# A transformer block on eight cores: new orders of work on four engines

### Which function is being tuned?

```python
# _ln_c: over the channels; image x is (384, 32, 32), n = 1024 tokens
qkv = (tokens @ qkv_w + qkv_b).reshape(b, n, 3, NUM_HEADS, HEAD_DIM)
...
attn = jnp.einsum('bhnd,bhmd->bhnm', q * scale, k)
attn = attn + _relative_bias(h, w, mlp_w1, mlp_b1, mlp_w2, mlp_b2)[None]
attn = jax.nn.softmax(attn, axis=-1)
out = jnp.einsum('bhnm,bhmd->bhnd', attn, v)
out = out.transpose(0, 2, 1, 3).reshape(b, n, c)
out = out @ proj_w + proj_b
...
# z = wg - wg.mean(); Wb = sign(z), group by group (5 groups of rows)
# y = x @ Wb.T + b; y = clip(y * 128 / (max|y| + eps), ...)
h = _bitlinear(x, W1, b1)          # 384 -> 1536
h = jax.nn.gelu(h, approximate=False)
out = _bitlinear(h, W2, b2)        # 1536 -> 384
...
x = x + _L0_conv_ref(_ln_c(x), ...)
t = t + _L0_ffn_ref(_ln_t(t), ...)
```

### Which lines change?

The lists of steps of all four engines are written anew; the steps are the same, and no operation changes. On the DMA queue of SyncE the load of the projection weights (load_weights(2)) stands ahead of that of the second layer's weights (load_weights(1)). On ScalarE lift, which adds the projection bias to the image in three passes, moves from behind e2.0 to behind e3.7. The diff, cut:

```diff
 PE_ORDER = order("""
-    qkh0.0 qkh1.0 qkh0.1 qk0.0 qk1.0 qk0.1 m0.0 m0.1 m0.2 m0.3 v0 m0.4 m0.5 m0.6 m0.7 v1 ct0 m1.0 m1.1 v2 s0.0 s0.1
-    s0.2 s0.3 m1.2 qkh1.1 m1.3 qk1.1 v3 m1.4 s0.4 m1.5 pv0.0 m1.6 m1.7 pv0.2 s0.5 pv0.1 ct1 s0.6 m2.0 qkh0.2 m2.1
-    qk0.2 s0.7 pv0.3 pv0.5 s1.0 m2.2 pv0.4 s1.1 s1.2 m2.3 m2.4 pv0.6 s1.3 qkh1.2 m2.5 qk1.2 pv0.7 s1.4 pv1.0 m2.6
-    m2.7 s1.5 pv1.2 m3.0 pv1.1 s1.6 ct2 pv1.3 s1.7 m3.1 qkh0.3 m3.2 qk0.3 pv1.5 s2.0 pv1.4 m3.3 s2.1 s2.2 pv1.6 m3.4
-    rb0 m3.5 s2.3 qkh1.3 m3.6 qk1.3 pv1.7 pv2.0 m3.7 s2.4 m4.0 pv2.2 ct3 m4.1 m4.2 s2.5 pv2.1 s2.6 pv2.3 s2.7 m4.3
-    pv2.5 m4.4 pv2.4 s3.0 s3.1 s3.2 pv2.6 m4.5 s3.3 pv2.7 s3.4 m4.6 pv3.0 m4.7 s3.5 pv3.2 m5.0 rb1 pv3.1 ct4 s3.6
-    s3.7 pv3.3 m5.1 pv3.5 m5.2 s4.0 s4.1 pv3.4 s4.2 s4.3 pv3.6 s4.4 pv3.7 m5.3 pv4.0 gsum0 m5.4 m5.5 pv4.2 m5.6 s4.5
-    pv4.1 s4.6 pv4.3 m5.7 rb2 s4.7 ct5 pv4.5 m6.0 m6.1 pv4.4 m6.2 pv4.6 s5.0 s5.1 s5.2 m6.3 pv4.7 s5.3 lot0 m6.4
-    pv5.0 m6.5 lot1 m6.6 pv5.2 s5.4 m6.7 s5.5 lot2 pv5.1 m7.0 ct6 m7.1 pv5.3 lot3 rb3 lot4 s5.6 s5.7 pv5.5 m7.2 m7.3
...
+    qkh0.0 qkh1.0 qkh0.1 qk0.0 qk1.0 qk0.1 m0.0 v0 m0.1 v1 m0.2 m0.3 qkh1.1 m0.4 qk1.1 v2 m0.5 m0.6 m0.7 v3 ct0 m1.0
+    m1.1 m1.2 m1.3 m1.4 s0.0 s0.1 s0.2 s0.3 s0.4 m1.5 pv0.0 m1.6 m1.7 pv0.2 s0.5 m2.0 pv0.1 ct1 m2.1 pv0.3 m2.2 s0.6
+    qkh0.2 m2.3 qk0.2 pv0.5 s0.7 pv0.4 s1.0 s1.1 s1.2 m2.4 pv0.6 m2.5 pv0.7 m2.6 pv1.0 s1.3 s1.4 m2.7 pv1.2 m3.0
+    m3.1 pv1.1 ct2 m3.2 pv1.3 s1.5 s1.6 s1.7 qkh1.2 m3.3 qk1.2 qkh0.3 qk0.3 m3.4 s2.0 pv1.5 pv1.4 s2.1 m3.5 pv1.6
+    m3.6 s2.2 s2.3 qkh1.3 m3.7 qk1.3 pv1.7 s2.4 pv2.0 m4.0 ct3 s2.5 pv2.2 m4.1 m4.2 pv2.1 s2.6 pv2.3 s2.7 rb0 m4.3
+    pv2.5 m4.4 s3.0 pv2.4 s3.1 s3.2 m4.5 pv2.6 s3.3 pv2.7 m4.6 s3.4 m4.7 pv3.0 m5.0 s3.5 pv3.2 ct4 m5.1 pv3.1 s3.6
+    s3.7 pv3.3 m5.2 m5.3 pv3.5 m5.4 pv3.4 s4.0 s4.1 s4.2 pv3.6 m5.5 s4.3 rb1 s4.4 pv3.7 m5.6 pv4.0 gsum0 m5.7 s4.5
+    pv4.2 ct5 pv4.1 rb2 s4.6 s4.7 m6.0 pv4.3 pv4.5 m6.1 m6.2 pv4.4 s5.0 s5.1 s5.2 pv4.6 m6.3 s5.3 lot0 pv4.7 m6.4
+    pv5.0 m6.5 s5.4 m6.6 pv5.2 m6.7 lot1 s5.5 pv5.1 m7.0 s5.6 ct6 pv5.3 s5.7 pv5.5 lot2 m7.1 rb3 m7.2 pv5.4 lot3
...
 DVE_ORDER = order("""
-    qk0.0 qk1.0 m0.0 qk0.1 m0.1 m0.2 m0.3 v0 m0.4 m0.5 m0.6 m0.7 v1 m1.0 m1.1 v2 s0.0 s0.2 s0.3 m1.2 m1.3 qk1.1 v3
...
-    m4.3 m4.4 s3.0 s3.2 m4.5 s3.3 m4.6 m4.7 ot1 s3.5 m5.0 rb1 s3.6 s3.7 ot2 m5.1 m5.2 s4.0 s4.2 s4.3 rsum0 m5.3
-    gsum0 m5.4 m5.5 m5.6 s4.5 s4.6 m5.7 rb2 s4.7 m6.0 m6.1 m6.2 ot3 s5.0 s5.2 m6.3 s5.3 m6.4 m6.5 m6.6 m6.7 s5.5
...
+    qk0.0 qk1.0 qk0.1 m0.0 v0 m0.1 v1 m0.2 m0.3 m0.4 qk1.1 v2 m0.5 m0.6 m0.7 v3 m1.0 m1.1 m1.2 m1.3 m1.4 s0.0 s0.2
...
+    m4.3 m4.4 s3.0 ot1 s3.2 m4.5 s3.3 m4.6 m4.7 m5.0 s3.5 m5.1 s3.6 s3.7 m5.2 m5.3 m5.4 s4.0 s4.2 m5.5 s4.3 rb1
+    rsum0 m5.6 gsum0 m5.7 ot2 s4.5 rb2 s4.6 s4.7 m6.0 m6.1 m6.2 s5.0 s5.2 m6.3 s5.3 m6.4 m6.5 m6.6 m6.7 s5.5 ot3
...
 ACT_ORDER = order("""
-    qk0.0 qk1.0 qk0.1 ct0 s0.1 e0.0 e0.2 qk1.1 e0.3 s0.4 e0.1 ct1 e0.5 e0.6 qk0.2 e0.4 e0.7 s1.1 e1.0 e1.2 e1.1
-    qk1.2 s1.4 sums0 e1.3 e1.5 ct2 e1.4 qk0.3 e1.6 s2.1 e2.0 lift e1.7 e2.2 qk1.3 e2.3 s2.4 e2.1 ct3 e2.5 e2.4
-    parts0 e2.6 e2.7 s3.1 sums1 e3.0 s3.4 e3.2 e3.1 sums2 e3.3 ct4 parts1 e3.5 e3.4 e3.7 e3.6 s4.1 e4.2 e4.0 s4.4
-    sums3 e4.3 sign0.0 e4.1 sign0.1 sign0.2 sign0.3 sign0.4 sign0.5 e4.5 sign0.6 e4.4 ct5 sign0.7 e4.6 sign0.8 e4.7
...
+    qk0.0 qk1.0 qk0.1 qk1.1 ct0 s0.1 e0.0 s0.4 e0.2 e0.1 e0.3 e0.4 ct1 e0.5 qk0.2 e0.6 e0.7 s1.1 e1.0 e1.2 e1.1 s1.4
+    e1.3 ct2 e1.5 sums0 qk1.2 e1.4 qk0.3 e1.6 e1.7 s2.1 e2.0 e2.1 e2.2 qk1.3 sums1 s2.4 ct3 e2.3 e2.4 e2.5 e2.6 s3.1
+    e2.7 parts0 e3.0 e3.2 s3.4 e3.1 sums2 ct4 e3.3 e3.4 e3.5 e3.6 e3.7 lift s4.1 e4.0 e4.2 e4.3 parts1 s4.4 e4.1
+    sign0.0 sign0.1 sign0.2 sign0.3 ct5 sign0.4 e4.4 sign0.5 e4.5 sign0.6 sign0.7 sign0.8 sign0.9 sign0.10 sign0.11
...
 POOL_ORDER = order("""
-    s0.1 s0.4 s1.1 s1.4 s2.1 s2.4 s3.1 parts0 s3.4 fold0.0 fold0.1 fold0.2 s4.1 s4.4 parts1 s5.1 parts2 pads s5.4
-    fold1.0 fold1.1 fold1.2 s6.1 parts3 s6.4 parts4 split s7.1 parts5 parts6 s7.4 parts7 rest1.0.0 rest1.1.0""")
+    s0.1 s0.4 s1.1 s1.4 s2.1 s2.4 s3.1 parts0 s3.4 fold0.0 fold0.1 fold0.2 s4.1 pads s4.4 parts1 s5.1 s5.4 parts2
+    fold1.0 fold1.1 fold1.2 s6.1 parts3 s6.4 parts4 s7.1 split parts5 parts6 s7.4 parts7 rest1.0.0 rest1.1.0""")
...
@@ -483,8 +483,8 @@
         swap_heads(3)
         load_weights(0)
         next_bias(3)
+        load_weights(2)
         load_weights(1)
-        load_weights(2)
         for i, n in enumerate(OWN_OUTS):
```

More of the change, by code:

```diff
@@ L90 @@
-    pv2.5 m4.4 pv2.4 s3.0 s3.1 s3.2 pv2.6 m4.5 s3.3 pv2.7 s3.4 m4.6 pv3.0 m4.7 s3.5 pv3.2 m5.0 rb1 pv3.1 ct4 s3.6
-    s3.7 pv3.3 m5.1 pv3.5 m5.2 s4.0 s4.1 pv3.4 s4.2 s4.3 pv3.6 s4.4 pv3.7 m5.3 pv4.0 gsum0 m5.4 m5.5 pv4.2 m5.6 s4.5
-    pv4.1 s4.6 pv4.3 m5.7 rb2 s4.7 ct5 pv4.5 m6.0 m6.1 pv4.4 m6.2 pv4.6 s5.0 s5.1 s5.2 m6.3 pv4.7 s5.3 lot0 m6.4
-    pv5.0 m6.5 lot1 m6.6 pv5.2 s5.4 m6.7 s5.5 lot2 pv5.1 m7.0 ct6 m7.1 pv5.3 lot3 rb3 lot4 s5.6 s5.7 pv5.5 m7.2 m7.3
-    pv5.4 lot5 m7.4 pv5.6 s6.0 s6.1 s6.2 s6.3 s6.4 pv5.7 m7.5 pv6.0 pv6.2 gsum1 s6.5 m7.6 rb4 pv6.1 m7.7 pv6.3 s6.6
@@ L95 @@
[L95 to L98, removed]
-DVE_ORDER = order("""
-    qk0.0 qk1.0 m0.0 qk0.1 m0.1 m0.2 m0.3 v0 m0.4 m0.5 m0.6 m0.7 v1 m1.0 m1.1 v2 s0.0 s0.2 s0.3 m1.2 m1.3 qk1.1 v3
-    m1.4 m1.5 m1.6 m1.7 s0.5 s0.6 m2.0 m2.1 qk0.2 s0.7 s1.0 m2.2 s1.2 m2.3 m2.4 s1.3 m2.5 qk1.2 m2.6 m2.7 s1.5 m3.0
-    s1.6 s1.7 m3.1 m3.2 qk0.3 s2.0 m3.3 s2.2 ot0 m3.4 rb0 m3.5 m3.6 s2.3 qk1.3 m3.7 m4.0 m4.1 s2.5 m4.2 s2.6 s2.7
-    m4.3 m4.4 s3.0 s3.2 m4.5 s3.3 m4.6 m4.7 ot1 s3.5 m5.0 rb1 s3.6 s3.7 ot2 m5.1 m5.2 s4.0 s4.2 s4.3 rsum0 m5.3
-    gsum0 m5.4 m5.5 m5.6 s4.5 s4.6 m5.7 rb2 s4.7 m6.0 m6.1 m6.2 ot3 s5.0 s5.2 m6.3 s5.3 m6.4 m6.5 m6.6 m6.7 s5.5
[L106 to L110, removed]
@@ new lines @@
+    pv2.5 m4.4 s3.0 pv2.4 s3.1 s3.2 m4.5 pv2.6 s3.3 pv2.7 m4.6 s3.4 m4.7 pv3.0 m5.0 s3.5 pv3.2 ct4 m5.1 pv3.1 s3.6
+    s3.7 pv3.3 m5.2 m5.3 pv3.5 m5.4 pv3.4 s4.0 s4.1 s4.2 pv3.6 m5.5 s4.3 rb1 s4.4 pv3.7 m5.6 pv4.0 gsum0 m5.7 s4.5
+    pv4.2 ct5 pv4.1 rb2 s4.6 s4.7 m6.0 pv4.3 pv4.5 m6.1 m6.2 pv4.4 s5.0 s5.1 s5.2 pv4.6 m6.3 s5.3 lot0 pv4.7 m6.4
+    pv5.0 m6.5 s5.4 m6.6 pv5.2 m6.7 lot1 s5.5 pv5.1 m7.0 s5.6 ct6 pv5.3 s5.7 pv5.5 lot2 m7.1 rb3 m7.2 pv5.4 lot3
+    s6.0 s6.1 m7.3 pv5.6 m7.4 lot4 s6.2 pv5.7 lot5 m7.5 s6.3 s6.4 pv6.0 s6.5 pv6.2 gsum1 m7.6 pv6.1 m7.7 pv6.3 s6.6
@@ new lines @@
+    s6.7 ct7 pv6.5 rb4 pv6.4 pv6.6 pv6.7 s7.0 s7.1 s7.2 s7.3 rb5 s7.4 pv7.0 s7.5 rb6 pv7.2 pa0.0 s7.6 pv7.1 pa1.0
+    lot6 pa2.0 pb0.0 pb1.0 lot7 s7.7 pb2.0 pv7.3 pv7.5 lot8 lot9 mean1.0 pv7.4 pv7.6 pa0.1 pv7.7 var1.0 ot7 lot10
+    lot11 rb7 rstd1.0 pa1.1 pb0.1 pa2.1 pb1.1 pb2.1 fa0.0 fa1.0 mean1.1 fa2.0 fa3.0 fa4.0 fa5.0 var1.1 fa6.0 fa7.0
+    rstd1.1 fa8.0 fa9.0 fa10.0 fa11.0 fa0.1 fa1.1 fa2.1 fa3.1 fa4.1 fa5.1 fa6.1 fa7.1 fa8.1 fa9.1 fa10.1 fa11.1""")
+DVE_ORDER = order("""
+    qk0.0 qk1.0 qk0.1 m0.0 v0 m0.1 v1 m0.2 m0.3 m0.4 qk1.1 v2 m0.5 m0.6 m0.7 v3 m1.0 m1.1 m1.2 m1.3 m1.4 s0.0 s0.2
+    s0.3 m1.5 m1.6 m1.7 s0.5 m2.0 m2.1 m2.2 m2.3 s0.6 qk0.2 s0.7 s1.0 s1.2 m2.4 m2.5 m2.6 s1.3 m2.7 m3.0 m3.1 m3.2
+    s1.5 s1.6 s1.7 qk1.2 m3.3 m3.4 qk0.3 ot0 s2.0 m3.5 m3.6 s2.2 s2.3 m3.7 qk1.3 m4.0 s2.5 m4.1 m4.2 s2.6 s2.7 rb0
+    m4.3 m4.4 s3.0 ot1 s3.2 m4.5 s3.3 m4.6 m4.7 m5.0 s3.5 m5.1 s3.6 s3.7 m5.2 m5.3 m5.4 s4.0 s4.2 m5.5 s4.3 rb1
+    rsum0 m5.6 gsum0 m5.7 ot2 s4.5 rb2 s4.6 s4.7 m6.0 m6.1 m6.2 s5.0 s5.2 m6.3 s5.3 m6.4 m6.5 m6.6 m6.7 s5.5 ot3
+    m7.0 s5.6 s5.7 m7.1 rb3 m7.2 s6.0 m7.3 m7.4 s6.2 m7.5 s6.3 rsum1 ot4 s6.5 gsum1 m7.6 m7.7 s6.6 s6.7 split rb4
+    ot5 s7.0 s7.2 s7.3 rb5 ot6 s7.5 rb6 pa0.0 s7.6 pa1.0 pa2.0 pb0.0 pb1.0 s7.7 pb2.0 xs1.0 centre1.0.0 centre1.0.1
+    centre1.0.2 sq1.0 pa0.1 ot7 rstd1.0 rb7 norm1.0.0 norm1.0.1 norm1.0.2 pa1.1 rest1.0.1 pb0.1 rest1.0.2 pa2.1
+    pb1.1 pb2.1 xs1.1 centre1.1.0 centre1.1.1 centre1.1.2 sq1.1 fa0.0 fa1.0 rstd1.1 norm1.1.0 fa2.0 norm1.1.1
+    norm1.1.2 rest1.1.1 rest1.1.2 fa3.0 fa4.0 fa5.0 fa6.0 fa7.0 fa8.0 fa9.0 fa10.0 fa11.0 fa0.1 fa1.1 fa2.1 fa3.1
@@ L118 @@
[L118 to L122, removed]
@@ L123 @@
-    high1.1.0 high1.1.1 high1.1.2 fa8.0 fa9.0 fa10.0 fa11.0 fa0.1 fa1.1 fa2.1 fa3.1 fa4.1 fa5.1 fa6.1 fa7.1 fa8.1
-    fa9.1 fa10.1 fa11.1""")
+    qk0.0 qk1.0 qk0.1 qk1.1 ct0 s0.1 e0.0 s0.4 e0.2 e0.1 e0.3 e0.4 ct1 e0.5 qk0.2 e0.6 e0.7 s1.1 e1.0 e1.2 e1.1 s1.4
+    e1.3 ct2 e1.5 sums0 qk1.2 e1.4 qk0.3 e1.6 e1.7 s2.1 e2.0 e2.1 e2.2 qk1.3 sums1 s2.4 ct3 e2.3 e2.4 e2.5 e2.6 s3.1
+    e2.7 parts0 e3.0 e3.2 s3.4 e3.1 sums2 ct4 e3.3 e3.4 e3.5 e3.6 e3.7 lift s4.1 e4.0 e4.2 e4.3 parts1 s4.4 e4.1
+    sign0.0 sign0.1 sign0.2 sign0.3 ct5 sign0.4 e4.4 sign0.5 e4.5 sign0.6 sign0.7 sign0.8 sign0.9 sign0.10 sign0.11
@@ new lines @@
+    e4.6 s5.1 e4.7 e5.0 sums3 lot0 parts2 e5.2 s5.4 e5.1 lot1 e5.3 e5.5 ct6 sums4 e5.4 lot2 e5.7 e5.6 lot3 s6.1
+    parts3 lot4 e6.0 lot5 e6.2 s6.4 e6.3 e6.1 sums5 e6.5 sign1.0 sign1.1 sign1.2 sign1.3 ct7 e6.4 e6.6 e6.7 sign1.4
```

(8 more changed lines are left out.)

### Where does the old version spend its time?

How to read it: one execution, slowest core, us unless ns; L and a number is a source line. 1 busy time by engine, 2 the same in 40 slices (tenths; PEclk the granted TensorE clock), 3 DMA queues, 4 the chain that set the end, 5 groups by cost and what they waited for, 6 DMA issues and landing times.

```text
span 357.7 us, 4579 instructions; the slowest of 8 cores (352.6 to 357.7 us)
## 1 busy us (share of the span) xinstructions
PE 308.8 (86%) x1720; PEld 126.2 (35%) x1720; DVE 274.7 (77%) x405; ACT 195.4 (55%) x254; POOL 105.0 (29%) x96
## 2 busy tenths in 40 slices
PE   0758878999999997999799998789999999999960
PEld 0326323442332331232122332134355554544450
DVE  6997686679788777988979789654828776589957
ACT  3755420063555473667768777886552565597030
POOL 6806520022022022188702888165002010000001
PEclk9986986899999999999799999999989999999995
DMA  5929999001002796808943700000000000000004
GB/s 161 235 59 230 235 201 167 2 0 44 3 0 45 154 203 128 266 1 155 199 84 110 223 2 1 2 0 2 0 0 2 0 2 0 1 3 0 0 2 176
DMA packets 12902, 27.69 MB, mean 77 GB/s; under 512 B 7056, under 2 KB 9488, under 8 KB 11856
## 3 DMA queue, kind: packets, MB, share of 16 engines
q1 hardware_dynamic: 10432, 25.14, 30.1%
q10 hardware_dynamic: 2448, 2.26, 2.9%
HBM read 24.47 MB, written 1.70 MB: 73 GB/s over the span
## 4 chain that ended last, share of the span: by engine, by line
PE 57%; DVE 14%; ACT 9%; DMA 7%; issue 5%; POOL 4%; ACTq 2%; SPq 1%; DVEq 0%; POOLq 0%
PE acc L721 10%; PE ring L816 9%; PE ring L788 9%; PE ring L704 7%; PE ring L649 6%; DMA bias<-tab 6%; PE ring L768 5%; PE ring L669 5%; POOL xn L559 3%; ACT xn L943 3%; PE ring L687 3%; ACT zp L905 2%; DVE qk L385 2%; DVE ring L1092 2%; DVE prod L1132 1%
## 5 line engine op out<-in xcount | busy, mean ns | idle before, releaser
L1092 DVE CUSTOM_DVE_ANT_1 ring<-ring,bias 128x1024 f32<-128x1024 f32 x64 | 77.6, 1239 | 9.1 <-PE ring L687 6.5
L905 ACT ACTIVATE zp<-zp 128x1024 f32<-128x1024 f32 x64 | 66.1, 1050 | 22.6 <-issue 10.3
L721 PE MATMUL acc<-zp,v 128*64 128x512 f32 x256 | 69.9, 629 | 3.6 <-ACT zp L905 3.6
L583 POOL TENSOR_TENSOR zp<-zp,bias 128x1024 f32<-128x1024 f32 x16 | 37.8, 2364 | 107.9 <-ACT zp L898 107.9
L1099 DVE TENSOR_TENSOR zp<-ring,bias 128x1024 f32<-128x1024 f32 x48 | 57.9, 1220 | 10.1 <-PE ring L704 9.1
L704 PE MATMUL ring<-qk 64*128 64x512 f16 x384 | 50.8, 382 | 1.0 <-DVE qk L1069 0.4
L649 PE MATMUL ring<-xn,room 128*128 128x512 f16 x144 | 33.5, 380 | 1.5 <-DVE xn L376 1.1
L687 PE MATMUL ring<-qk 64*128 64x512 f16 x96 | 26.9, 400 | 8.1 <-DVE cm L1092 3.4
L788 PE MATMUL ring<-xn,room 128*128 128x512 f16 x144 | 31.7, 379 | 0.0
L704 PEld LDWEIGHTS ring<-qk 64*128 64x128 f16 x384 | 15.9, 95 | 37.5 <-issue 13.4
L898 ACT ACTIVATE zp<-ring 128x1024 f32<-128x1024 f32 x16 | 16.4, 1023 | 17.3 <-PE ring L704 15.7
(11 more groups left out here) (151 smaller groups left out, 457.9 us busy)
## 6 DMA issues: line engine op xcount, KB each, us to landing
bias<-tab SPq DMA_DIRECT2D x14, 952.0 KB, 17.7
room<-L_ffn_W SPq DMA_DIRECT2D x2, 2304.0 KB, 10.4
bias<-tab ACTq DMA_DIRECT2D x2, 952.0 KB, 14.6
room<-L_conv_qkv_w SPq DMA_DIRECT2D x1, 1728.0 KB, 10.3
t<-x SPq DMA_DIRECT2D x3, 512.0 KB, 6.4
out<-t SPq DMA_DIRECT2D x5, 256.0 KB, 2.2
qk<-L_conv_proj_w SPq DMA_DIRECT2D x2, 288.0 KB, 4.4
xo<-qk SPq DMA_DIRECT2D x4, 128.0 KB, 2.3
```

Of the source, the lines that this page charges most:

```text
L583: nc.gpsimd.tensor_tensor(scores, scores, score_bias(u, j), ALU.add).then_inc(S["pool_added"], 1)
L721: last = nc.tensor.matmul(acc[SEAT * hh:SEAT * (hh + 1), f, :], v[:, j, 2 * p + hh, :], zp[:, (u * NT + j) % Z, hh, :], start=first, stop= ...
L905: nc.scalar.activation(probs(u, j), probs(u, j), ACT.Exp, scale=SCALE).then_inc(S["p_ready"], 1)
L1092: nc.vector.tensor_tensor_reduce(out=image(buf[:, :]), in0=image(buf[:, :]), in1=max_bias(u, hh, i), scale=1.0, scalar=-3.0e38, op0=ALU.ad ...
```

### What were the times without the change?

| | |
|---|---|
| time, median of 3 runs | 359.97 us (359.16 to 360.27) |
| time of the profiled execution | 359.84 us |
| its span on core 3, the slowest | 357.7 us |
| spans of the 8 cores | 352.6 to 357.7 us |
| mean granted TensorE clock of the cores | 0.943 (core 3) to 0.961 |
| TensorE matmul busy | 308.8 us (86%) |
| VectorE busy | 274.7 us (77%) |
| ScalarE busy | 195.4 us (55%) |
| GpSimd busy | 105.0 us (29%) |

### Faster or slower?

Change in run time: +0.65%.

The changed kernel takes 362.44 us (median of four executions) against 360.12 us for the kernel before in the same comparison: ratio 1.0065, 95% interval 1.004 to 1.009. It is slower by 2.3 us, where 3.5 us less was forecast.

The account below looks back on a forecast made before the run. TensorE, busy 308.8 of 357.7 us, was taken as the engine to look at. Gains of 1.5, 1.5 and 2 us, less 1.5 us for new waits, gave 356.5 us, with 8 in 10 between 352 and 361.5.

Parts of the forecast that it names:

- The start: Start of the attention part: v0 and v1 behind m0.0 and m0.1 let VectorE's maxima run under TensorE's matmuls; 1.5 us won.
- The cover of the bias's load: Pair 2's bias: more work between s1.7 and m4.0, some 2 us more cover, shortens TensorE's wait; 1.5 us won.
- The group sums: Group sum of the first weights: two more m steps ahead of it shrink the wait and half clock; 2 us won.
- The signs of the second weights: Signs of the second weights, ScalarE busy 6.41 of 6.5 us, TensorE 4.91: this idle time stays; no gain counted.
- The allowance for new waits: New waits between lists that no longer match: 1.5 us set against the 5 us of gains.
- The way to the other side: Rows of m steps: VectorE falls behind, scores wait, clock halves; ends at 362 us; chance of a slower kernel 0.21.

### Why was the prediction wrong?

356.5 us was forecast, and 362.44 us measured. The main cause: the new lists bring TensorE to the first maxima of pair 2 earlier (131.6 us, 134.8 before, medians of the cores), but the bias that these need arrives no earlier: at 139.4 us on the slowest core, 139.3 before. On the median core its load left at 117.7 us and landed at 139.2, before at 115.5 and 137.1. TensorE's wait there grew from 2.2 to 5.9 us on the slowest cores, and its granted clock was 0.65 between 141 and 147 us, where it was 1.00 before. With the load of that bias put ahead of the head swap in SyncE's list, and one dependent step moved so that it wouldn't wait for a slowed small DMA, the changed kernel ran at 0.9993 of the time before (0.9968 to 1.0019), where unedited it ran at 1.0065; the second edit alone left it at 1.0079. On the typical core not all came back: with both edits its span is 355.9 us, unedited 358.5, and 354.4 in the kernel before. And in the kernel before, the same load held back by 6.0 us cost 8.7 us on undisturbed cores. That the late load is the main cause of the loss is shown; that nothing else in the lists costs time is not, as the wait could never be taken out whole: in the run with both edits the copy made by the head swap, now behind the load, held TensorE for 3.5 to 4.5 us. The runs account for about 3 us of the 5.9 us between forecast and result; the rest goes by readings of the traces, below.

Point by point:

- **The start (1.5 us forecast).** With the first projections of values put among the maxima, TensorE was to stall less. The mechanism held: between 50 and 60 us TensorE was busy 9.43 us at clock 1.00, not 7.80 at 0.66. But the first exact scores moved from 69 to 74 us (medians), and there new waits came: 4.93 of 7 us busy between 68 and 75 us, against 6.80 before, and 13.68 of 15 against 15.00 up to 90 us. Idle time (a stretch less TensorE's busy time) and lost clock (its length times what the granted clock lacks to 1), each as the median of the cores, together fell by 5.2 us from 34 to 60 us and rose by 4.8 us from 60 to 105 us. The step sized one half of a trade.
- **The cover of the bias's load (1.5 us forecast). This step failed.** The prediction said that s1.7 releases the load, and counted the work from there to m4.0: two half projections more, some 2 us more cover. But those half projections are those of qk1.2, and the head swap that waits for qk1.2 stands ahead of the load in SyncE's list. s1.7 was read at 111.7 us and the load went out at 117.85. The very steps that were counted as cover held the transfer that they were to cover. SyncE's own list, which at this place didn't change, was left out of the count. The cover was also mis-sized: from the read of s1.7 to the start of m4.0 it grew from 19.5 to 20.0 us on every core, by 0.5 and not by 2, as s1.5 to s1.7 now stand in a row and VectorE reads the last of them 2.2 us after TensorE has made it, 1.3 us before.
- **The group sums (2 us forecast).** A shorter wait for the sums of the first weights, and less half clock behind it, were forecast. Near in size: from 165 to 185 us idle and clock together went from 4.6 to 3.1 us. All of it is clock: the waits at the sums fell from 2.0 to 0.5 us in all, but other waits filled the idle time (2.9 and 3.1 us), while the granted clock from 165 to 180 us was 1.00, not 0.89 (medians; 0.79 on the slowest core). The lists have three more m steps ahead of the sum (m5.4 to m5.6), where the prediction counted two.
- **The signs of the second weights (no change forecast).** As a sum that held, but the idle time moved back rather than stayed: 2.5 us between 210 and 225 us became 0.1, 2.6 between 225 and 245 became 4.8.
- **The allowance for new waits (1.5 us, set against the sum).** Too small by far: the wait for the bias alone took 4.4 us more of idle time (medians, 2.2 to 6.6 us from 130 to 150 us), with a clock of 0.83 on top.
- **The way to the other side.** It was said that VectorE could fall behind where m steps stand in a row, that scores wait and the clock halves, and that 362 us would come of it. The size was near, but at the largest wait by another mechanism: there VectorE stood idle itself, 7.9 us for the DMA. At 70 to 75 us, though, what was described did happen. In the row of m1.0 to m1.4, TensorE's last two steps and the first scores behind them each wait for VectorE's maxima (core 6):

```profile
71.99 0.60 PE L687 MATMUL ring<-qk 64*128 64x512 f16 x2 [0.59 <-DVE cm L1092]
73.17 0.75 PE L687 MATMUL ring<-qk 64*128 64x512 f16 x2 [0.58 <-DVE cm L1092]
74.35 4.91 PE L704 MATMUL ring<-qk 64*128 64x512 f16 x30 [0.43 <-DVE cm L1092]
```

  The granted clock fell to 0.50 on all eight cores between 73 and 76 us, where it was 1.00 before. That is part of the 4.8 us above; no run took it out by itself.

On the clock: on core 6 of the changed kernel the trace shows it fall from 2.4 to 1.2 GHz at 138 us, within the 5.9 us pause, and return at 145 us, while TensorE works on. In the kernel before it stayed at full around the pause of 2.2 us on core 3; but on two other cores, with pauses of 1.8 and 2.1 us, it also fell for a while (0.91 from 130 to 150 us). The Trainium skill, TensorE: Matmul & The Clock Gate, "What's actually happening", says that idleness is the throttled state and activity lifts it; by that rule, the trace agrees.

### What carries over to other kernels?

An order of work must be checked against every list that waits for it, the DMA queue's above all: a transfer leaves only when its own condition and that of everything ahead of it in its queue hold. When steps are moved into the shadow of a transfer, ask whether one of them is what the queue waits for. And a transfer let out earlier is not free: here the 3.8 MB load delayed a 2 KB DMA issued just ahead of it by 12 us and a small copy issued behind it by 17 us, so small transfers that are soon needed want to be out well before the large one.

### What did the runs show of the hardware that was not expected?

- **A small DMA beside a large one can take seven times as long, and 0.6 us decide.** With the load put ahead of the head swap in the changed kernel, ScalarE's queue issued the two 2 KB DMAs of the sums at 110.4 and 111.0 us (core 4), and SyncE's queue the 3.8 MB load at 111.2 us. The first took 2.0 us, which is the median in the kernel before, the second 14.1 us (11.3 to 14.4 us on the eight cores). In the kernel before the longest took 12.1 us, issued at 172.6 us, when the bias of pair 3 was on its way. The Trainium skill, DMA: Bandwidth & Descriptors, "Queues, rings and completion order", says that a DMA's increment of its semaphore lands only after all earlier writes of that DMA engine, across its queues. Whether writes of the load stood ahead of the increment of a DMA issued 0.2 us before it no trace here shows, and no run tells this from plain sharing of the engines.
- **A third level of the clock, by pairs of cores.** With the load held in the kernel before, cores 2, 3, 6 and 7 spanned 376.2 to 378.8 us and cores 0, 1, 4 and 5 362.9 to 363.9 us. Core 3 of that run, by stretch:

```profile
core 3: us, PE busy (x) PEld busy (x) DVE busy (x) ACT busy (x) POOL busy (x), PEclk, DMA share, GB/s
160.00:180.00 20.00, 19.93 (x113) 5.50 (x109) 14.86 (x22) 12.12 (x15) 17.00 (x19) 0.81 0.39 72
180.00:220.00 40.00, 38.77 (x228) 11.94 (x226) 34.58 (x51) 30.01 (x40) 18.99 (x15) 0.81 0.56 137
220.00:260.00 40.00, 38.84 (x228) 13.41 (x225) 24.39 (x38) 29.59 (x36) 19.94 (x17) 0.81 0.01 1
```

  The granted clock is 0.81, between the two levels, from 152 us on for over 100 us. With the load first in the changed kernel, cores 0 to 3 had it from 273 us nearly to the end. Going by the mean clock, a lowered core never came alone: it always took both cores of a pair (0 and 1, 2 and 3, ...). The kernel before showed no such core in the 25 executions that ran beside the edited kernels, apart from one in which a whole die ran at 0.80 to 0.81. Of the changed and edited kernels, those that let the load out early had lowered cores in 6 of 6 and 7 of 11 executions, the one that held it in 4 of 4, and the one with only the weights' loads exchanged in 3 of 4; the other three had them in 1 of 4, 1 of 9 and 1 of 4. So the time of the bias's load doesn't set it alone. The Trainium skill, on the page TensorE: Matmul & The Clock Gate, "Seeing it yourself", tells of a peak-current limit that sets 13/16 of the clock (0.8125) for a whole die. The level agrees; here one pair of a die had it while the other had not, and the measurement decides. What sets it off was not tried.
